# Second layer of a two-layer transformer block in float32: tables loaded through dummy activations, key projection and transposes moved behind other products, output group with the feed-forward part first

## The chip, the cores and the metric

The kernel runs on one core of a Trainium2 chip. The time is the device time of one execution in microseconds. The kernel before took 926.78 us in the median of 3 runs (913.06, 926.78 and 931.07). Profiles are of one further execution.

## The reference, cut to what matters

The input is 4 batches of 1024 tokens with 128 channels, float32. Each of two layers normalises the tokens and adds an attention part and a feed-forward part, both of the same normalised tokens. Layer 0's attention is softmax attention with 16 query heads. Layer 1's is a causal linear attention with 64 heads of 2 channels, where a softmax over 2 channels is a sigmoid of their difference:

```python
q = heads(x @ Wq.T + bq); k = heads(x @ Wk.T + bk); v = heads(x @ Wv.T + bv)
be = jnp.exp(beta)
q = jax.nn.softmax(be * q, axis=-1)
k = jax.nn.softmax(be * k, axis=-1)
kv = jnp.cumsum(jnp.einsum('zsD,zsd->zsDd', k, v), axis=1)
kn = jnp.cumsum(k, axis=1)
num = jnp.einsum('zsD,zsDd->zsd', q, kv)
den = jnp.sum(q * kn, axis=-1, keepdims=True)
out = num / den                       # then @ Wo.T + bo
...
h = jax.nn.silu(gate) * up            # 384 hidden channels, three blocks of 128
x = x + attention(xn) + h @ w_down.T
```

## The kernel before

The program is written for each engine by hand: every engine has its own list of instructions, which it works off in order, and semaphores tie the lists together. Nothing is scheduled by a tool. Layer 0 and its softmax attention fill the first 749 us; the change touches that part in one instruction only (the memset of a small tile). What follows is layer 1, in the functions called `mix(b)`, one on each engine, for the batches b = 0 to 3. A batch is two halves of 512 tokens, `tc` = 0 and 1; c = 2b+tc counts the halves.

TensorE (`mix` at L1280). `qkv` makes query, value and key products of a half, each 128x512 (L1242, L1244, L1246). Query and key share bank 0 of PSUM, so the key product waits until ScalarE has read the query twice. `project_ctx` (L1128) is layer 0's output product for the next batch. `pair_sums` (L1253) adds denominators over the two channels of a head. `gates_and_ups` makes three pairs of gate and up products (L1064) into two banks, which ScalarE frees. `project` is the output group: for each of four token tiles three small products of the hidden channels (L1270) and one of attention's result (L1272), 16 in all, into bank 7, which VectorE's `add_y1` reads. `turn_xn1` transposes the normalised tokens of the next batch (L1045), 4 tiles into each of two banks. A float32 product shows as two records in the trace.

ScalarE (`mix` at L785). For each half: four sigmoids (L791, L793 of the query, L797, L799 of the key), then for each of three blocks silu of the gate (L697) and a copy of the up product (L699), each into one of two slots, which GpSimd frees. In the second half `std1` (L742) takes a square root after the sigmoids; after the last block follow `normalise1` (L748), 8 activations that normalise the next batch's tokens, and `take_xnT1` (L754), two copies of the transposed tokens. Sigmoid, silu and square root are in different tables; where the function changes, the compiler puts a table load ahead of the activation. Where an activation waits for two semaphores, the load carries the first of the two waits.

VectorE (`mix` at L1018). `add_proj` (L945) adds layer 0's attention to the residual of the next batch; for its first half it waits until GpSimd has added the bias to the tokens it is to overwrite (`bias_x1`, L649). `statistics` and `normalise` make mean and deviation. `linear_attention` multiplies value by key sigmoids (L971, two products) and makes three running sums (L980). `divide` takes the reciprocal of the denominator (L993) and multiplies (L997); its result is attention's, and the output group waits for it. `add_y1` (L1004) adds the output group to the residual.

GpSimd (`mix` at L653). `hidden` multiplies silu by up for three blocks (L603), `combine` makes the denominator's product (L639) after the first running sum and the numerator (`weigh`, L311 twice and L313 once), `bias_x1` ends the batch.

The transposed tokens are in `xnT`, and layer 1 uses the same 1024 columns for each batch. The last results of layer 0's attention pass through the columns behind them (`ctx_in`, `rec_in`, `ctx_n`).

## Time and profile before

| | |
|---|---|
| runs | 913.06, 926.78, 931.07 us |
| the profiled execution | 910.82 us |
| its span, first to last instruction | 909.0 us |
| its mean granted TensorE clock | 0.968 of full |
| busy over the span | TensorE 92%, VectorE 80%, ScalarE 78%, GpSimd 20% |

The profile shows for each engine when an instruction ran, how long its engine stood idle before it, and which instruction released it. The shares over the whole span are set by layer 0. For layer 1 one reads stretches of the trace.

### The profile page before, as it was taken

What the parts mean: (1) busy time and instruction counts of PE and PEld (TensorE: products, weight loads), DVE (VectorE), ACT (ScalarE), POOL (GpSimd) and SP (SyncE); (2) the same over time, 40 slices, a digit from 0 to 9 for tenths busy, and PEclk for the clock granted to TensorE, in tenths of its full rate; (3) what the DMA queues carried; (4) which work ended last, traced back from release to release, by engine and by line L of the source; (5) the groups of instructions that cost most, each with busy time, mean ns of one, the idle gap of its engine ahead of it and who ended that gap; (6) DMA issues with size and microseconds to landing.
All of it is one profiled execution on the core that took longest, in us unless ns stands there. A gap on an engine that the chain in (4) does not pass through costs nothing.

```text
span 909.0 us, 17502 instructions
## 1 busy us (share of the span) xinstructions
PE 834.2 (92%) x7041; PEld 281.4 (31%) x7041; DVE 724.6 (80%) x838; ACT 709.8 (78%) x1283; POOL 183.8 (20%) x181
## 2 busy tenths in 40 slices
PE   1999999999999999999999999999999897788786
PEld 1444443222222222222222222222222223444444
DVE  5645676999999999999999999999994006575565
ACT  1744336999999999999999999999998897565650
POOL 6166660000010010010001001001001005465642
PEclk9999996999999999999999999999999699898998
DMA  6063113123121231223212312123021102010001
GB/s 169 10 125 70 47 42 61 23 46 67 29 70 36 66 75 35 48 69 58 49 36 58 77 30 70 35 64 88 2 48 56 42 1 73 0 36 23 13 12 35
DMA packets 38361, 45.33 MB, mean 50 GB/s; under 512 B 12948, under 2 KB 27812, under 8 KB 36744
## 3 DMA queue, kind: packets, MB, share of 16 engines
q1 hardware_dynamic: 35016, 42.50, 20.7%
q10 hardware_dynamic: 2784, 1.58, 0.7%
q8 instruction: 55, 0.90, 0.5%
q0 software_dynamic: 480, 0.14, 0.1%
q14 instruction: 26, 0.21, 0.1%
HBM read 26.10 MB, written 13.63 MB: 44 GB/s over the span
## 4 chain that ended last, share of the span: by engine, by line
PE 85%; ACT 8%; DVE 3%; issue 1%; DMA 1%; SPq 1%; POOL 0%; DVEq 0%; ACTq 0%
PE ps L1189 32%; PE ps L1175 29%; PE ps L1064 8%; PE ps L1154 5%; PE ps L1081 3%; PE ps L1270 3%; ACT probs L773 2%; ACT qa L748 1%; ACT L697 1%; DMA xres<-_attn_hidden_states_dram 1%; PE ps L1246 1%; PE ps L1272 1%; ACT arena L697 1%; PE ps L1253 1%; PE ps L1242 1%
## 5 line engine op out<-in xcount | busy, mean ns | idle before, releaser
L888 DVE TENSOR_REDUCE negmax<-ps 128x1 f32<-128x1024 f32 x512 | 585.6, 1210 | 48.9 <-PE ps L1154 48.9
L773 ACT ACTIVATE probs<-ps 128x512 f32<-128x512 f32 x1024 | 549.1, 595 | 34.6 <-PE ps L1175 12.9
L1189 PE MATMUL ps<-probs,v_st 128*32 128x256 f32 x4096 | 330.7, 395 | 10.3 <-ACT probs L773 10.3
L1175 PE MATMUL ps<-qb,kb 50*128 50x512 bf16 x1024 | 315.1, 386 | 4.4 <-ACT probs L773 3.6
L1154 PE MATMUL ps<-ka,qa 48*128 48x512 bf16 x1024 | 312.1, 384 | 1.3 <-DVE negmax L888 1.3
L1189 PEld LDWEIGHTS ps<-probs,v_st 128*32 128x32 f32 x4096 | 81.0, 108 | 227.8 <-ACT probs L773 214.6
L1175 PEld LDWEIGHTS ps<-qb,kb 50*128 50x128 bf16 x1024 | 63.7, 93 | 221.7 <-ACT probs L773 209.4
L1064 PE MATMUL ps<-xnT,wT 128*128 128x512 f32 x192 | 96.3, 622 | 13.3 <-ACT arena L697 11.1
L603 POOL TENSOR_TENSOR arena<-arena 128x512 f32<-128x512 f32 x48 | 61.2, 1275 | 152.5 <-ACT arena L699 151.7
L321 POOL CAST nm_parts<-nm_turned 128x32 bf16<-128x32 f32 x15 | 3.1, 209 | 435.0 <-DVE nm_turned L896 435.0
L1154 PEld LDWEIGHTS ps<-ka,qa 48*128 48x128 bf16 x1024 | 58.6, 94 | 25.6 <-DVE negmax L888 18.1
L1064 PEld LDWEIGHTS ps<-xnT,wT 128*128 128x128 f32 x192 | 33.3, 194 | 55.9 <-issue 27.2
L697 ACT ACTIVATE arena<-ps 128x512 f32<-128x512 f32 x48 | 28.7, 598 | 26.9 <-PE ps L1064 25.0
L699 ACT COPY arena<-ps 128x512 f32<-128x512 f32 x48 | 28.1, 585 | 17.2 <-PE ps L1064 17.0
L909 DVE RECIPROCAL rsum<-sums 128x64 f32<-128x64 f32 x8 | 4.3, 540 | 45.0 <-DMA sums<-c_scr 45.0
L623 POOL TENSOR_TENSOR xnT<-xnT 64x1024 f32<-64x1024 f32 x8 | 18.8, 2352 | 100.1 <-DMA xnT<-r_scr 100.1
L722 ACT COPY arena<-ps 128x512 f32<-128x512 f32 x8 | 4.7, 585 | 36.2 <-PE ps L1081 36.2
L945 DVE TENSOR_TENSOR arena<-xres,ps 128x512 f32<-128x512 f32 x8 | 5.5, 688 | 33.4 <-PE ps L1128 33.3
L993 DVE RECIPROCAL arena<-ps 128x512 f32<-128x512 f32 x8 | 26.8, 3344 | 4.5 <-PE ps L1253 4.5
L1081 PE MATMUL ps<-wT,arena 128*128 128x128 f32 x192 | 30.2, 306 | 0.0
L1270 PE MATMUL ps<-wT,arena 128*128 128x128 f32 x192 | 28.4, 286 | 1.3 <-DVE arena L1004 1.3
L1081 PEld LDWEIGHTS ps<-wT,arena 128*128 128x128 f32 x192 | 25.6, 208 | 10.6 <-issue 10.6
(115 smaller groups left out, 482.3 us busy)
## 6 DMA issues: line engine op xcount, KB each, us to landing
qa<-q_near SPq DMA_DIRECT2D x16, 256.0 KB, 4.2
qb<-q_near SPq DMA_DIRECT2D x16, 256.0 KB, 4.3
v_st<-arena SPq DMA_DIRECT2D x16, 256.0 KB, 4.1
c_scr<-ctx_raw SPq DMA_DIRECT2D x16, 256.0 KB, 2.0
xres<-_attn_hidden_states_dram SPq DMA_DIRECT2D x8, 256.0 KB, 6.4
q_near<-arena SPq DMA_DIRECT2D x32, 64.0 KB
q_far<-arena SPq DMA_DIRECT2D x32, 64.0 KB
qa<-q_far SPq DMA_DIRECT2D x16, 128.0 KB, 4.2
```

The source lines that it names most:

```text
L603: nc.gpsimd.tensor_tensor(hid[:, tc, k, :], act_g[:, slot, :], up[:, slot, :], ALU.mult).then_inc(h_ready[layer], 1)
L697: nc.scalar.activation(act_g[:, slot, :], src, ACT.Silu).then_inc(gu_taken[layer], 1)
L699: nc.scalar.copy(up[:, slot, :], src).then_inc(gu_taken[layer], 1)
L773: nc.scalar.activation(probs[:, g % 2, k, :], ps[:, b_bank(g, k), :], ACT.Exp).then_inc(exp_done, 1)
L888: nc.vector.tensor_reduce(negmax[:, par, h, tt:tt + 1], ps[:, slot:slot + 2, :], AX.XY, ALU.max, negate=True).then_inc(max_taken, 1)
L993: nc.vector.reciprocal(p4[:, tc, :], ps[:, DEN_BANK, :]).then_inc(rden_ready, 1)
L1064: nc.tensor.matmul(ps[:, gu_bank(layer, at), :], wT[:, (W_GATE, W_UP)[r][layer] + k, :], rhs, start=True, stop=True).then_inc(gu_done[laye ...
L1081: last = nc.tensor.matmul(ps[:, 7, t * D:(t + 1) * D], hid0[:, (c - 1) % 2, k, t * P:(t + 1) * P], wT[:, W_DOWN[0] + k, :], start=(k == 0) ...
L1154: mm = nc.tensor.matmul(ps[:, 2 * (pos % 2) + half, :], qa[rows, par, h, tt * P:(tt + 1) * P], ka[rows, par, half * CH:(half + 1) * CH], s ...
L1175: nc.tensor.matmul(ps[:, b_bank(g, k), :], kb[rows, par, kt * P:(kt + 1) * P], qb[rows, par, 4 * slot + k, :], start=True, stop=True).then ...
L1189: last = nc.tensor.matmul(ps[32 * q:32 * q + 32, 7, cols], v_st[:, par, kt, slot, :], probs[:, g % 2, q, cols], start=(u_g == 0 and half = ...
L1270: nc.tensor.matmul(dst, hid1[:, tc, k, n * P:(n + 1) * P], wT[:, W_DOWN[1] + k, :], start=(k == 0), stop=False)
```

## The change

The diff, without unchanged functions:

```diff
+        table = sb("table", [P, 1])
...
+        def xnT1(b, n):
+            at = b % 2 * T + n * CH
+            return xnT[:, at:at + CH]
...
-            def combine(b, tc):
+            def den_product(b, tc):
                 c = 2 * b + tc
                 pool.wait_ge(scans, 3 * c + 1)
...
+            def numerator(b, tc):
+                c = 2 * b + tc
                 pool.wait_ge(scans, 3 * c + 3)
...
                 for tc in range(2):
+                    if not (is_last(b) and tc == 1):
+                        den_product(b, tc)
                     hidden(1, 2 * b + tc, tc, silu1, up1, hid1)
-                    combine(b, tc)
+                    numerator(b, tc)
...
             def take_xnT1(b):
+                if b == 1:
+                    act.wait_ge(ctx_n_ready, PAIRS)
...
+            def load_table(func):
+                nc.scalar.activation(table[:, :], table[:, :], func)
...
+            load_table(ACT.Sigmoid)
...
                     if tc == 1 and not is_last(b):
                         std1(b + 1)
+                    load_table(ACT.Silu)
                     for k in range(BLK):
+                        if tc == 1 and not is_last(b) and k == 2:
+                            take_xnT1(b + 1)
                         silu_and_up(1, BLK * c + k, BLK * tc + k, silu1, up1)
-                if not is_last(b):
-                    normalise1(b + 1)
-                    take_xnT1(b + 1)
+                        if tc == 1 and not is_last(b) and k == 0:
+                            normalise1(b + 1)
+                    if not (is_last(b) and tc == 1):
+                        load_table(ACT.Sigmoid)
...
-                linear_attention(b, 1)
+                products(b, 1)
+                if not is_last(b):
+                    normalise(b + 1)
+                running_sums(b, 1)
                 if is_last(b):
                     last_den()
-                else:
-                    normalise(b + 1)
...
                 pe.wait_ge(h_ready[1], BLK * (c + 1))
-                pe.wait_ge(attn_ready, c + 1)
                 wait(pe, x_added[1], c)
                 for n in range(TPC):
-                    dst = ps[:, 7, n * D:(n + 1) * D]
                     for k in range(BLK):
-                        nc.tensor.matmul(dst, hid1[:, tc, k, n * P:(n + 1) * P], wT[:, W_DOWN[1] + k, :],
-                                         start=(k == 0), stop=False)
-                    last = nc.tensor.matmul(dst, attn[:, tc, n * P:(n + 1) * P], wT[:, W_O1, :],
-                                            start=False, stop=True)
+                        nc.tensor.matmul(ps[:, 7, n * D:(n + 1) * D], hid1[:, tc, k, n * P:(n + 1) * P],
+                                         wT[:, W_DOWN[1] + k, :], start=(n == 0 and k == 0), stop=False,
+                                         skip_group_check=True)
+                pe.wait_ge(attn_ready, c + 1)
+                for n in range(TPC):
+                    last = nc.tensor.matmul(ps[:, 7, n * D:(n + 1) * D], attn[:, tc, n * P:(n + 1) * P], wT[:, W_O1, :],
+                                            start=False, stop=(n == TPC - 1), skip_group_check=True)
...
-                qkv(b, 0)
+                qv(b, 0)
                 if not is_last(b):
                     project_ctx(b + 1, 0)
                 if not is_first(b):
                     pair_sums(b - 1, 1)
+                key(b, 0)
+                if not is_first(b):
                     project(b - 1, 0)
                 gates_and_ups(b, 0)
+                qv(b, 1)
                 if not is_last(b):
                     project_ctx(b + 1, 1)
-                qkv(b, 1)
+                pair_sums(b, 0)
+                key(b, 1)
                 if not is_first(b):
                     project(b - 1, 1)
                 gates_and_ups(b, 1, range(TPC))
-                pair_sums(b, 0)
-                gates_and_ups(b, 1, range(TPC, 2 * BLK))
                 if not is_last(b):
                     for n in range(2):
                         turn_xn1(b + 1, n)
+                gates_and_ups(b, 1, range(TPC, 2 * BLK))
```

`qkv` is split into `qv` and `key`, `linear_attention` into `products` and `running_sums`, `combine` into `den_product` and `numerator`. The transposed tokens of layer 1 lie in two places by turns (`xnT1`), and for batch 1 ScalarE first waits until GpSimd has read what lay there. A dummy activation of one column follows wherever a table is to be loaded.

TensorE from the second pair of gates in the second half of batch 1 into batch 2, before (L1064 gates and ups, L1253 pair sums, L1045 transposes, L1242, L1244 and L1246 query, value and key, L1128 context, L1270 and L1272 the output group's start):

```order
L1064 MATMUL ps<-xnT,wT 128x512 x4
L1253 MATMUL ps<-arena,pair 128x512
L1064 MATMUL ps<-xnT,wT 128x512 x2
L1045 MATMUL ps<-ident,qa 128x128 x8
L1242 MATMUL ps<-xnT,wT 128x512
L1244 MATMUL ps<-xnT,wT 128x512
L1246 MATMUL ps<-xnT,wT 128x512
```

and after (L1090 gates and ups, L1071 transposes, L1267, L1269 and L1274 query, value and key, L1154 context, L1281 pair sums, L1296 and L1301 the output group):

```order
L1090 MATMUL ps<-xnT,wT 128x512 x4
L1071 MATMUL ps<-ident,qa 128x128 x8
L1090 MATMUL ps<-xnT,wT 128x512 x2
L1267 MATMUL ps<-xnT,wT 128x512
L1269 MATMUL ps<-xnT,wT 128x512
L1154 MATMUL ps<-wT,qa 128x128 x4
L1281 MATMUL ps<-arena,pair 128x512
L1274 MATMUL ps<-xnT,wT 128x512
L1296 MATMUL ps<-wT,arena 128x128 x12
L1301 MATMUL ps<-wT,arena 128x128 x4
```

The transposes moved ahead of the last pair of gates, the key product behind context and pair sums, and the pair sums of a batch's first half from among its second half's gates to the place ahead of the second key.

ScalarE in the same place, with the semaphores that each instruction waits for, before (L742 square root, L697 and L699 silu and copy, L748 normalise, L754 copies of the transposed tokens, L791 the query's first sigmoid):

```order
L742 ACT_TABLE_LOAD
L742 ACTIVATE rstd<-vare 128x8 [waits ln_step]
L697 ACT_TABLE_LOAD [waits gu_done1]
L697 ACTIVATE arena<-ps 128x512 [waits h_ready1]
...
L748 ACTIVATE qa<-arena,nmr,rstd 128x128 [waits x1_turned,ln_step]
L748 ACTIVATE qa<-arena,nmr,rstd 128x128 x7
L754 COPY xnT<-ps 128x512 [waits x1_turned] x2
L791 ACT_TABLE_LOAD [waits num_step]
L791 ACTIVATE arena<-ps,cols 128x512 [waits qk1_done]
```

and after (L752 square root, L771 dummy, L707 and L709 silu and copy, L758 normalise, L766 copies; batch 0's, where the first copy has the one more wait):

```order
L752 ACT_TABLE_LOAD
L752 ACTIVATE rstd<-vare 128x8 [waits ln_step]
L771 ACT_TABLE_LOAD
L771 ACTIVATE table<-table 128x1
L707 ACTIVATE arena<-ps 128x512 [waits gu_done1,h_ready1]
L709 COPY arena<-ps 128x512 [waits gu_done1]
L758 ACTIVATE qa<-arena,nmr,rstd 128x128 [waits x1_turned,ln_step]
L758 ACTIVATE qa<-arena,nmr,rstd 128x128 x7
L707 ACTIVATE arena<-ps 128x512 [waits gu_done1,h_ready1]
L709 COPY arena<-ps 128x512 [waits gu_done1]
L766 COPY xnT<-ps 128x512 [waits x1_turned,ctx_n_ready]
L766 COPY xnT<-ps 128x512 [waits x1_turned]
```

The silu load no longer waits for the gate product, and the normalisation and the copies moved from behind all three blocks to between them.

## Rows read from the trace of the kernel before

**Rows 1.** Windows, layer 1 by batch: length, each engine's busy time, TensorE clock, DMA.

```profile
749.10:782.50 33.40, 23.91 (x62) 10.41 (x63) 20.21 (x38) 23.44 (x37) 17.95 (x14) 0.90 0.17 50
782.50:820.30 37.80, 31.35 (x128) 17.92 (x128) 24.95 (x40) 23.39 (x37) 20.80 (x17) 0.91 0.09 28
820.30:857.80 37.50, 30.54 (x129) 17.37 (x129) 24.82 (x40) 23.36 (x37) 19.96 (x17) 0.95 0.05 15
857.80:909.00 51.20, 38.91 (x170) 24.34 (x170) 26.80 (x21) 17.75 (x24) 21.70 (x17) 0.90 0.07 21
```

**Rows 2.** Timeline, turn to batch 2: start, duration, instruction, idle before it and releaser.

```profile
815.30 3.18 ACT L748 ACTIVATE qa<-arena,nmr,rstd 128x128 f32<-128x128 f32 x8
...
816.71 1.72 POOL L639 TENSOR_TENSOR arena<-arena 128x512 f32<-128x512 f32 x1
817.00 1.11 PE L1045 MATMUL ps<-ident,qa 128*128 128x128 f32 x4 [2.22 <-ACT qa L748]
...
818.38 2.49 POOL L311 TENSOR_TENSOR arena<-arena 128x512 f32<-128x512 f32 x2
...
820.33 2.07 PE L1242 MATMUL ps<-xnT,wT 128*128 128x512 f32 x2 [0.68 <-ACT xnT L754]
...
822.17 2.49 POOL L649 TENSOR_TENSOR xres<-arena,bo_b 128x512 f32<-128x512 f32 x2
...
826.09 0.69 DVE L945 TENSOR_TENSOR arena<-xres,ps 128x512 f32<-128x512 f32 x1 [8.20 <-PE ps L1128]
826.65 0.83 PE L1270 MATMUL ps<-wT,arena 128*128 128x128 f32 x6
...
830.22 1.88 PE L1064 MATMUL ps<-xnT,wT 128*128 128x512 f32 x4
831.33 1.28 ACT L697 ACT_TABLE_LOAD   x1 [4.78 <-PE ps L1064]
...
832.62 0.60 ACT L697 ACTIVATE arena<-ps 128x512 f32<-128x512 f32 x1
...
833.27 3.86 PE L1064 MATMUL ps<-xnT,wT 128*128 128x512 f32 x8 [1.17 <-ACT arena L697]
```

**Rows 3.** Timeline, second half of batch 2.

```profile
837.77 1.28 ACT L791 ACT_TABLE_LOAD   x1
...
837.86 1.02 PE L1242 MATMUL ps<-xnT,wT 128*128 128x512 f32 x2
838.06 0.69 DVE L945 TENSOR_TENSOR arena<-xres,ps 128x512 f32<-128x512 f32 x1 [1.45 <-PE ps L1128]
...
839.07 0.78 ACT L791 ACTIVATE arena<-ps,cols 128x512 f32<-128x512 f32 x1
...
840.57 1.12 PE L1246 MATMUL ps<-xnT,wT 128*128 128x512 f32 x2 [0.83 <-ACT arena L793]
841.13 0.44 DVE L958 TENSOR_SCALAR vare<-mv 128x8 f32<-128x8 f32 x1
```

**Rows 4.** Windows of TensorE: length, busy time, granted clock, DMA.

```profile
817.00:823.50 6.50, 5.40 (x12) 0.50 0.13 40
824.00:852.00 28.00, 24.84 (x116) 1.00 0.04 10
```

**Rows 5.** Groups of instructions in layer 1: busy us, mean ns, idle before.

```profile
L980 DVE TENSOR_TENSOR_SCAN arena<-ps,arena 128x512 f32<-128x512 f32 x24 | 28.3, 1236 | 0.3
L993 DVE RECIPROCAL arena<-ps 128x512 f32<-128x512 f32 x8 | 26.8, 3344 | 4.5 <-PE ps L1253 4.5
...
L971 DVE SCALAR_TENSOR_TENSOR arena<-ps,cols,arena 128x512 f32<-128x512 f32 x16 | 11.3, 744 | 19.5 <-ACT arena L799 19.5
...
L742 ACT ACTIVATE rstd<-vare 128x8 f32<-128x8 f32 x3 | 0.6, 208 | 0.0
```

**Rows 6.** Timeline of the last batch: its first half's reciprocal, the last output group.

```profile
889.06 3.34 DVE L993 RECIPROCAL arena<-ps 128x512 f32<-128x512 f32 x1
...
901.57 0.91 PE L1270 MATMUL ps<-wT,arena 128*128 128x128 f32 x6 [0.97 <-DVE arena L1004]
```

More of the change, by code:

```diff
@@ L1020, in mix @@
                     add_proj(b + 1, 0)
-                linear_attention(b, 0)
+                products(b, 0)
+                running_sums(b, 0)
                 if not is_first(b):
```

27 lines of the change are left out of this document (15 added, 12 removed).

## The prediction

> **What bounds the kernel now.** Read the busy time by stretch first. The second layer is the last 160 us of the 909.0 us span, one batch after another, and the products of a batch (here "S" is the start of its query product) are 37.8 and 37.5 us apart in the middle [rows 1]. In those stretches TensorE is busy 31 us, VectorE 25, ScalarE 23, GpSimd 20: no engine is full, so what counts is where TensorE stands still. The change touches nothing before 749 us, so the first 749 us stay.
>
> Then the timeline, from the end of one batch to the middle of the next [rows 2]. After its last gate TensorE waits 2.22 us for the normalised tokens, transposes as ScalarE delivers (eight activations, 3.18 us), waits 0.68 us for the copies, and only then issues the query product. From the end of the gates (817.00-2.22=814.78) to the query product's start at 820.33 that is 5.5 us. In its two half-speed products (2.07 us for a pair of records against 1.02 [rows 3]) the pause costs more: the granted clock is 0.50, the 1.2 GHz level, for 6.5 us around it [rows 4]. Next, before the feed-forward chain of each half, TensorE waits 1.17 us: ScalarE had stood 4.78 us, and yet loaded the silu table (1.28 us) only when the first gate was there, since the load carries the gate's wait. Sigmoid's load does not: it ran before the query product was done [rows 3]. Last, TensorE waits 0.83 us with the key product for the query's sigmoids, since both use bank 0 [rows 3].
>
> **The change, by walking the queues.** Times are in us after S; prices are rows of before. One 512-wide product is 0.86 (two records, 1.02 [rows 3], less the 0.16 by which neighbours overlap); an output group of 16 small ones is 3.57 (826.65 to 830.22), the context product of 4 a quarter of it, 0.89; three gate-and-up pairs on two banks 1.88+1.88+1.72=5.48 (the row of 3.86 at 833.27 holds two pairs, paced by silu; the last pair has only its own issue) [rows 2]. A product's result is read 1.23 after its start.
>
> Second half first, G being its first gate. Silu is ready (its table loaded right after the square root), so the 1.17 us is gone; silu and copy of block 0 end at G+2.67, eight normalisations of 3.18 follow to 5.86, block 1 to 6.9, two copies of the turned tokens to 8.0. TensorE: two pairs to G+3.6, idle 0.77 until the fourth normalised tile (1.70 after the first, as 817.00 stands to 815.30 [rows 2]), transpose 0.55 (half of 1.11 at half clock), idle 1.0, transpose 0.55, third pair to G+8.18. The copies are done by then, and double buffering lets them be, so the next S is G+8.18: the transposes are hidden, but only partly, since ScalarE's eight activations now stand in front of block 1.
>
> First half of a batch. The last batch's third pair has its second product issued at S-0.86; its result is there 1.23 later and copied in 0.58, so ScalarE is busy to S+0.95. Then come sigmoid's table 1.28 and its dummy 0.2 (nearest row: 208 ns for 8 columns; bounds nothing and 0.6, a 512-wide silu; I take 0.2 as the sizes are nearest) [rows 2, 5] and two sigmoids, 1.45: key at S+3.98. There are 16 dummies and as many table loads as before; only what stands on a path to a key or a first gate counts. In front of it now stand query, value, context and pair sums, 3.47 together: 0.51 idle. The move pays 0.8 at most and gives most of it back to the table that comes later than before. Key to 4.84, output group to 8.41, six gates to 13.89.
>
> What is new is on GpSimd. Its block 2 multiplication starts at S+0.95 too: 1.25 (half of 2.49), three weighings 3.79 (818.38 to 822.17), bias 2.49 [rows 2], done at S+8.5. VectorE's first instruction of the batch waits for that bias. Before, the bias ended at 822.17+2.49=824.66 and VectorE waited for a product until 826.09, [8.20 <-PE] [rows 2]; now the bias is the later one, by over 5 us. So: add 0.69 to S+9.3, two products of 0.74 to 10.7, three scans of 1.24 to 14.25 [rows 5]. The denominator product now stands ahead of the gates' multiplication on GpSimd and waits for the first scan: it runs 12.0 to 13.3, and block 0's multiplication, on which silu of block 2 waits, follows to 14.6. Silu 2 is 1.2 late, ScalarE ends at 15.7, table, dummy and sigmoids to 18.7. VectorE's reciprocal (3.34) runs to 17.65 [rows 5], and the pair sums, now before the key, wait for it: TensorE idles 16.5 to 17.65, then 0.25 more for the sigmoids. Key 18.75 to 19.6, output group to 23.2=G. VectorE's add and statistics (838.06 to 841.57, 3.5 us [rows 3]) end at 22.6, the square root's table is already loaded, silu's is ready at 24.4, and the first gate's result is due at G+1.23: no wait. Next S=23.2+8.18=31.4.
>
> The same by terms: 29.46 of issue and transposing gaps (six products 5.16, context 1.78, pair sums 1.72, output groups 7.14, gates 5.48 and 8.18) plus 0.51, 1.15 and 0.25 of new waits is 31.4, against 37.8 and 37.5: **12.5 us** for the two middle batches. VectorE ends such a batch at about S+33.4, before the next group needs it at S+36.2, so it does not bind.
>
> Batch 0: silu's load was never late in its first half, and the dummies add 0.2 each to that chain; the denominator holds GpSimd, key of the second half is 0.9 late (764.6). Its silu waits for statistics, square root and silu tables until 770.3, TensorE idles 3.7 and restarts at half clock, about as before; what remains is the turn, and the walk puts S of batch 1 at 778.7, not at 782.5 [rows 1]: **3.8**. Last batch: no bias and no statistics. Key 3.98, group, gates to 13.9, second key 17.8, its sigmoids to 20.5, products, scans, the denominator of VectorE (1.5) and so the reciprocal at S+27.1. Before it stood at 889.06, S+31.3 [rows 6]; the 19.9 us after it stay: **4.2**.
>
> **Output group, feed-forward first: zero.** Beside attention's result the group waits for its bank, freed by VectorE's addition of the previous group. That stands in VectorE's queue behind the reciprocal and division that make attention's result, so the 12 products can't start earlier than before. Only batch 0's first group has no such wait, and it is reached late. The last group's start is that addition too, 0.97 after TensorE fell idle [rows 6]. If it did work, at most the last 12 of 16 products, 2.7 us; below nothing only if the single accumulation group cost time, which no row suggests.
>
> Gross 12.5+3.8+4.2=20.5. **Clock:** where TensorE's long pauses were the clock fell [rows 2, 4]; after the single 1.17 us pause it did not (1.00 from 824 to 852) [rows 4]. The new turn has pauses of 0.77 and 1.0 with a transpose between: between these cases. Bounds: nothing, or two products (1.7) to one whole 6.5 us stretch at half (3.2) in each of three turns, so 0 to 10. I take 2, since the pauses are nearer the 1.17 than the 2.22. The Trainium skill (TensorE: Matmul & The Clock Gate, Part 4: PE-mode transpose) says that a transpose doesn't count as busy for the gate; by that rule pauses and transposes would be one pause of 2.9, and rival 2 would hold. No row here separates a transpose from a pause.
>
> The Trainium skill (ScalarE: Activation LUTs, "What ACT_TABLE_LOAD costs") gives a table switch 1283 ns plus a 1380 ns drain. The row has the 1283 (1.28), and the next activation starts 0.01 after it (831.33+1.28 to 832.62) [rows 2], so the trace disagrees on the drain. With it the sigmoid table would push each key 1.4 us further, 10 us in all.
>
> Net gain 18.5: 909.0 becomes 890.5 of span, 910.82 becomes 892.3 for an execution like the profiled one. The runs shown lie at 913.06, 926.78 and 931.07; against their median I get 926.8-18.5=**908.3**.
>
> **Rivals.** (1) GpSimd's ring binds: bias, VectorE's add, scan, denominator, block 0, silu 2. For it: it is closed once per batch and already late by 2 us in my walk. Against: TensorE's pauses hide part. If its eight GpSimd operations took 1.7 each, as one beside VectorE did (the 1.72 at 816.71 [rows 2]), not 1.25, the ring would be 3.6 longer, in three batches 11: gain about 8, 919. (2) The clock falls in each of the three turns after the pauses of 0.77 and 1.0, and the next query and value products cost 1.7 more, as the 2.07 against 1.02 shows [rows 2, 3]: 20.5-5.1=15.4, 911.4. For it: TensorE works 0.55 of 2.3 us there. Against: it had just worked, and the pauses that went before a fall were longer. (3) The clock stays full and the waits that I walked into (0.51, 1.15, 0.25 in three batches) overlap better than I think: gain 25, 902. (4) Slower: the pauses of the turn pull the clock down and the small waits hold it there, as half speed feeds itself. Place: from the turn through keys and groups. A batch has 28 us of products at full clock. The gain is gone once 20.5 us of them run at half that did not before; with 14 in each of the middle batches it is 926.8-20.5+28=934. Against: with 0.83 and 1.17 waits the clock held 1.00 for 28 us [rows 4]. (5) The change does not do what it says: for the output group I expect that; for the tables it would need the load to keep its wait, and the order shows it without one.
>
> **Chances.** Forecast (gain 17 to 24) 0.45; clock falling in each turn (12 to 17) 0.18; GpSimd's ring (under 12) 0.2; more than 24 0.13; slower 0.04. Faster by over 2% (about what a measurement of this kernel tells from no change; 18.5 us) takes three quarters of the forecast and the fourth case, 0.47; within 2% 0.51; slower 0.02. The range goes from the lowest run shown less 23 to the median less 8: 890 to 919.
>
> **What would show it.** Right: silu tables with no wait ahead of them, no 1.17 us gap at the second gate, S apart by 31 to 32, transposes between gates with two gaps near 1 us, VectorE's first add released by GpSimd at S+8.5, pair sums of the second half waiting for the reciprocal, output groups still starting at attention's result. Wrong: S apart by 34 or more, half clock through a group, or groups starting before the division.

## The result, and the profile after

The changed kernel takes 887.43 us in the median of 4 runs (886.66 to 889.0), against 919.92 (912.58 to 931.07) for the kernel before on the same chip: **faster**, ratio 0.973 with a 95% interval of 0.972 to 0.975. Most kernels here have shorter and longer executions, some 15 us apart in layer 0 (layer 1 then starts near 765 us, not near 750); ratios compare the shorter ones alone, and batches can be compared in either. The profiled execution took 888.11 us with a span of 886.3, so 22.7 less than before.

By batch of layer 1, the windows of the changed kernel (length, then PE, PEld, DVE, ACT and POOL busy, TensorE clock, DMA) that answer to [rows 1]:

```profile
750.50:777.80 27.30, 20.69 (x62) 9.53 (x63) 19.10 (x37) 22.54 (x39) 14.74 (x11) 1.00 0.19 61
777.80:808.70 30.90, 28.69 (x129) 16.83 (x128) 22.67 (x39) 23.72 (x41) 20.35 (x16) 1.00 0.09 26
808.70:840.00 31.30, 28.73 (x130) 16.87 (x129) 23.87 (x41) 23.76 (x41) 20.71 (x16) 1.00 0.06 18
840.00:886.30 46.30, 37.38 (x171) 23.91 (x169) 29.21 (x24) 19.22 (x30) 25.04 (x19) 0.93 0.10 29
```

Layer 1 went from 159.9 us to 135.8: 6.1 less in batch 0, 6.9 and 6.2 in the middle ones, 4.9 in the last. It began 1.4 us later (750.50). Kernels below that differ from the changed one only inside layer 1 begin it between 748.7 and 752.2, so the 1.4 need not be the change's. So 24.1 in layer 1 are 22.7 in the span. TensorE's busy time fell too (31.35 to 28.69 in batch 1): what had run at half clock ran at full.

The turn from batch 1 to batch 2 and what follows, from the timeline of the changed kernel (start, duration, instruction, idle before it and releaser), beside [rows 2, 3]:

```profile
800.41 1.28 ACT L771 ACT_TABLE_LOAD   x1
800.78 3.75 PE L1090 MATMUL ps<-xnT,wT 128*128 128x512 f32 x8
803.18 3.18 ACT L758 ACTIVATE qa<-arena,nmr,rstd 128x128 f32<-128x128 f32 x8
804.88 0.66 PE L1071 MATMUL ps<-ident,qa 128*128 128x128 f32 x4 [0.35 <-ACT qa L758]
806.42 0.66 PE L1071 MATMUL ps<-ident,qa 128*128 128x128 f32 x4 [0.88 <-ACT qa L758]
806.91 1.97 PE L1090 MATMUL ps<-xnT,wT 128*128 128x512 f32 x4
808.72 1.02 PE L1267 MATMUL ps<-xnT,wT 128*128 128x512 f32 x2
809.59 1.65 POOL L608 TENSOR_TENSOR arena<-arena 128x512 f32<-128x512 f32 x1 [0.91 <-ACT arena L709]
812.41 1.12 PE L1274 MATMUL ps<-xnT,wT 128*128 128x512 f32 x2
814.99 2.49 POOL L657 TENSOR_TENSOR xres<-arena,bo_b 128x512 f32<-128x512 f32 x2
817.57 0.69 DVE L966 TENSOR_TENSOR arena<-xres,ps 128x512 f32<-128x512 f32 x1 [6.87 <-POOL xres L657]
822.41 1.02 PE L1267 MATMUL ps<-xnT,wT 128*128 128x512 f32 x2
823.44 0.60 ACT L707 ACTIVATE arena<-ps 128x512 f32<-128x512 f32 x1 [2.12 <-POOL arena L608]
826.46 1.10 PE L1281 MATMUL ps<-arena,pair 128*128 128x512 f32 x2 [1.28 <-DVE arena L1017]
827.41 1.13 PE L1274 MATMUL ps<-xnT,wT 128*128 128x512 f32 x2
```

The reader sees: silu's table (800.41) is loaded before the gate product has begun, and four gate and up products follow without a pause. The turn has pauses of 0.35 and 0.88 us in place of 2.22, 0.43 and 0.68, and the query's pair of records takes 1.02, not 2.07. The new wait is the last rows': VectorE's first addition is released by GpSimd's bias, 8.85 us after the batch's start, and the pair sums wait 1.28 us for its reciprocal (0.92 in batch 1).

TensorE's clock, in windows of the changed kernel (length, busy, granted clock, DMA), against [rows 4]:

```profile
752.00:869.00 117.00, 102.21 (x420) 1.00 0.10 28
871.00:877.00 6.00, 5.82 (x27) 0.55 0.15 44
```

and the end of the last batch, against [rows 6] and, as the first line here, the last pair sums of the kernel before:

```profile
892.55 2.04 PE L1253 MATMUL ps<-arena,pair 128*128 128x512 f32 x2 [3.35 <-DVE arena L993]
...
866.26 3.35 DVE L1017 RECIPROCAL arena<-ps 128x512 f32<-128x512 f32 x1
869.76 2.04 PE L1281 MATMUL ps<-arena,pair 128*128 128x512 f32 x2 [2.25 <-DVE arena L1017]
871.98 5.04 PE L1296 MATMUL ps<-wT,arena 128*128 128x128 f32 x24 [0.18 <-DVE arena L1028]
878.88 2.92 PE L1296 MATMUL ps<-wT,arena 128*128 128x128 f32 x24 [0.97 <-DVE arena L1028]
```

The clock is full for 117 us and falls once, after the pause of 2.25 us ahead of the last pair sums: 24 records take 5.04 us there and 2.92 later. The kernel before had that pause too, 3.35 us long. The groups of instructions in layer 1 (busy us, mean ns, idle before), first the pair sums of the kernel before, then the changed kernel, against [rows 5]:

```profile
L1253 PE MATMUL ps<-arena,pair 128*128 128x512 f32 x16 | 10.1, 718 | 3.3 <-DVE arena L993 3.3
...
L1017 DVE RECIPROCAL arena<-ps 128x512 f32<-128x512 f32 x8 | 26.7, 3337 | 0.0
L1281 PE MATMUL ps<-arena,pair 128*128 128x512 f32 x16 | 9.3, 668 | 4.5 <-DVE arena L1017 4.5
L966 DVE TENSOR_TENSOR arena<-xres,ps 128x512 f32<-128x512 f32 x6 | 4.1, 683 | 17.7 <-POOL xres L657 14.6 <-PE ps L1154 3.0
```

VectorE's work did not become cheaper (reciprocals 26.8 and 26.7 us); TensorE's did only where half clock became full. What moved is who waits: the reciprocal no longer waits for pair sums (4.5 before, 0.0 now). The pair sums wait for reciprocals in the middle batches too now (0.92 and 1.28) and less at the end (2.25 for 3.35): 4.5 in all for 3.3.

### The profile page after: what moved, and what is told of

Same layout as the page of the kernel before. It is cut to its first block, busy times and chain, and to the rows that moved or that the text cites. A ratio compares the mean times of both kernels' runs of the same rounds, so it can differ in the third digit from the quotient of the medians.

```text
span 886.3 us, 17519 instructions
## 1 busy us (share of the span) xinstructions
PE 825.3 (93%) x7041; PEld 278.7 (31%) x7041; DVE 722.7 (82%) x839; ACT 711.3 (80%) x1299; POOL 184.4 (21%) x181
## 4 chain that ended last, share of the span: by engine, by line
PE 82%; ACT 6%; DVE 6%; POOL 2%; issue 2%; DMA 1%; SPq 0%; DVEq 0%; POOLq 0%; ACTq 0%
PE ps L1215 33%; PE ps L1201 30%; PE ps L1090 7%; PE ps L1180 5%; PE ps L1107 3%; PE ps L1296 2%; ACT probs L789 2%; DMA xres<-_attn_hidden_states_dram 1%; ACT qa L758 1%; DVE arena L1017 1%; DVE arena L1004 1%; PE ps L1274 1%; DVE probs L866 1%; POOL xres L657 1%; POOL arena L316 1%
## 5 line engine op out<-in xcount | busy, mean ns | idle before, releaser
L789 ACT ACTIVATE probs<-ps 128x512 f32<-128x512 f32 x1024 | 549.1, 595 | 34.6 <-PE ps L1201 12.9
L1090 PE MATMUL ps<-xnT,wT 128*128 128x512 f32 x192 | 93.7, 612 | 7.4 <-ACT arena L707 5.2
L1180 PEld LDWEIGHTS ps<-ka,qa 48*128 48x128 bf16 x1024 | 58.6, 94 | 25.6 <-DVE negmax L909 18.1
L707 ACT ACTIVATE arena<-ps 128x512 f32<-128x512 f32 x48 | 28.6, 597 | 26.2 <-PE ps L1090 21.9
L1090 PEld LDWEIGHTS ps<-xnT,wT 128*128 128x128 f32 x192 | 32.2, 189 | 47.5 <-issue 22.0
L709 ACT COPY arena<-ps 128x512 f32<-128x512 f32 x48 | 28.1, 585 | 16.3 <-PE ps L1090 15.9
L1107 PE MATMUL ps<-wT,arena 128*128 128x128 f32 x192 | 30.2, 306 | 0.0
L1107 PEld LDWEIGHTS ps<-wT,arena 128*128 128x128 f32 x192 | 25.6, 208 | 10.6 <-issue 10.6
L1004 DVE TENSOR_TENSOR_SCAN arena<-ps,arena 128x512 f32<-128x512 f32 x24 | 28.3, 1236 | 0.2
L1017 DVE RECIPROCAL arena<-ps 128x512 f32<-128x512 f32 x8 | 26.7, 3337 | 0.0
```

The costliest lines, as they stand in the source:

```text
L707: nc.scalar.activation(act_g[:, slot, :], src, ACT.Silu).then_inc(gu_taken[layer], 1)
L709: nc.scalar.copy(up[:, slot, :], src).then_inc(gu_taken[layer], 1)
L789: nc.scalar.activation(probs[:, g % 2, k, :], ps[:, b_bank(g, k), :], ACT.Exp).then_inc(exp_done, 1)
L1004: nc.vector.tensor_tensor_scan(dst[:, tc, :], ps[:, ONES_BANK, :], k[:, tc, :], start, ALU.mult, ALU.add).then_inc(scans, 1)
L1017: nc.vector.reciprocal(p4[:, tc, :], ps[:, DEN_BANK, :]).then_inc(rden_ready, 1)
L1090: nc.tensor.matmul(ps[:, gu_bank(layer, at), :], wT[:, (W_GATE, W_UP)[r][layer] + k, :], rhs, start=True, stop=True).then_inc(gu_done[laye ...
```

## The experiments

Layer 1 by batch, in us, from the starts of the query products in each profile, and the ratio of runs to the kernel before on the same chip. Line numbers differ from kernel to kernel; the tiles tell which instruction it is. Batch 0 holds a term that varies from one execution to the next, whatever the kernel: after the pause of 3.25 or 3.34 us in its second half, four gate and up records took 1.98 us (full clock) in the changed kernel, e3, e4, e5, e8 and e10, 3.78 (half) in the kernel before, e1, e2 and e11, and 2.85 and 2.60 in e9 and e12. Between the ends lie some 1.3 us in the changed kernel and some 2.6 in the kernel before. So the middle and last batches are the safer comparison.

| kernel | batch 0, 1, 2, 3 | layer 1 | ratio (95%) |
|---|---|---|---|
| before | 33.4, 37.8, 37.5, 51.2 | 159.9 | |
| changed | 27.3, 30.9, 31.3, 46.3 | 135.8 | 0.973 (0.972 to 0.975) |
| e1, before with dummies | 35.5, 37.6, 37.6, 49.3 | 160.0 | 1.001 (0.998 to 1.005) |
| e5, before with silu's dummies | 30.8, 35.8, 35.1, 50.2 | 151.9 | none |
| e2, before with the turn | 29.0, 33.8, 33.8, 52.1 | 148.7 | 0.987 (0.986 to 0.989) |
| e3, changed, no dummies | 27.1, 32.1, 32.1, 44.8 | 136.1 | 0.974 (0.971 to 0.977) |
| e4, changed, old group | 27.4, 30.9, 31.2, 46.3 | 135.8 | 0.972 (0.969 to 0.975) |
| e6, changed, key first | 29.1, 33.4, 33.4, 44.7 | 140.5 | 0.980 (0.977 to 0.982) |
| e8, changed, old GpSimd order | 27.5, 32.2, 32.1, 47.6 | 139.4 | 0.979 (0.976 to 0.982) |
| e7, changed, one long pause | 31.1, 34.4, 34.4, 45.8 | 145.7 | 0.984 (0.982 to 0.987) |
| e9, changed, early bias | 27.6, 29.9, 29.8, 46.9 | 134.1 | 0.971 (0.969 to 0.973) |
| e10, changed, second bank | 27.3, 30.8, 31.2, 40.6 | 129.9 | none |
| e11, both | 28.6, 29.9, 29.8, 40.5 | 128.8 | 0.967 (0.965 to 0.969) |
| e12, both, no dummies | 27.5, 31.9, 31.9, 42.6 | 133.9 | 0.973 (0.970 to 0.977) |

### One part at a time on the kernel before

**e1, all dummies.**

```diff
             take_ctx(PAIRS - 1, 1)
+            load_table(ACT.Sigmoid)
...
                         std1(b + 1)
+                    load_table(ACT.Silu)
                     for k in range(BLK):
                         silu_and_up(1, BLK * c + k, BLK * tc + k, silu1, up1)
+                    if not (is_last(b) and tc == 1):
+                        load_table(ACT.Sigmoid)
                 if not is_last(b):
                     normalise1(b + 1)
```

> The kernel before with the sixteen dummy activations alone. Theory (each edit pays what the walk of the queues gives it): the 1.17 us wait at the second gate pair goes in six halves (both of batches 1 to 3), 7.0 us; the first half of batch 0 has none to lose and the second half of batch 0 waits for the square root anyway; dummies of 0.2 delay a key in four second halves and cost 0.4 in batch 0. Net 5 to 6 us faster, a ratio near 0.994, no 1.17 us gap in the rows of batches 1 to 3. Rival (the gap is only moved to the next wait, for a bank or for GpSimd): 0 to 2 us.

Measured: ratio 1.001, nothing. The 1.17 us gaps are gone, and something else took their place. Timeline of e1, the turn to batch 1:

```profile
778.18 1.28 ACT L760 ACT_TABLE_LOAD   x1
779.47 0.20 ACT L760 ACTIVATE table<-table 128x1 f32<-128x1 f32 x1
779.58 3.17 ACT L749 ACTIVATE qa<-arena,nmr,rstd 128x128 f32<-128x128 f32 x8
781.27 0.66 PE L1055 MATMUL ps<-ident,qa 128*128 128x128 f32 x4 [3.73 <-ACT qa L749]
782.81 1.12 PE L1055 MATMUL ps<-ident,qa 128*128 128x128 f32 x4 [0.88 <-ACT qa L749]
784.60 2.07 PE L1252 MATMUL ps<-xnT,wT 128*128 128x512 f32 x2 [0.68 <-ACT xnT L755]
```

Sigmoid's dummy stands ahead of the normalising, and its 1.28 + 0.20 lengthen the pause before the transposes from 2.22 to 3.73 us. In the changed kernel normalising comes earlier, and the same dummy has only the query's sigmoids behind it, which need the table anyway: what a load costs depends on what stands behind it in the queue.

**e5, silu's dummies alone**: as e1 without the two lines for sigmoid.

> The kernel before with the eight silu dummies alone; sigmoid's table is loaded by the compiler where it was. Theory A (the gaps of 1.17 us are worth what they last; the first experiment lost them again because its sigmoid dummies loaded a table in the turn, 1.5 us each, between the gates and the normalising): 6 gaps, 7 us, less dummies of 0.2, 5 to 7 us faster. Theory B (the gaps are slack of VectorE's chain in the last batch, where the reciprocals follow one another, and a TensorE that is ready earlier only waits longer and falls to half clock in the tail): 3 to 5 us faster, with the last batch no shorter than before.

Measured: layer 1 is 8.0 us shorter (2.6, 2.0, 2.4, 1.0 by batch). Batch 0's 2.6 is not the dummies'. It is the clock behind the pause there:

```profile
787.29 1.98 PE L1071 MATMUL ps<-xnT,wT 128*128 128x512 f32 x4 [3.34 <-ACT arena L698]
```

In the kernel before the same records took 3.78 us after 3.25, and its pair sums behind them 1.91 for 1.02 here. The other three batches give 5.4, inside what theory A expected; one whole execution took 905.30 us against a median of 911.15 for the kernel before, 5.9 less. There is no ratio. So silu's dummies are worth some 5.5 us on the kernel before, and in e1 sigmoid's take about as much back. The last batch gave 1.0 of its two gaps' 2.34.

**e2, the turn alone** (transposes ahead of the last gates, normalising and copies between the blocks, two places for the turned tokens, VectorE's `normalise` ahead of the running sums):

```diff
                     for k in range(BLK):
+                        if tc == 1 and not is_last(b) and k == 2:
+                            take_xnT1(b + 1)
                         silu_and_up(1, BLK * c + k, BLK * tc + k, silu1, up1)
-                if not is_last(b):
-                    normalise1(b + 1)
-                    take_xnT1(b + 1)
+                        if tc == 1 and not is_last(b) and k == 0:
+                            normalise1(b + 1)
...
                 pair_sums(b, 0)
-                gates_and_ups(b, 1, range(TPC, 2 * BLK))
                 if not is_last(b):
                     for n in range(2):
                         turn_xn1(b + 1, n)
+                gates_and_ups(b, 1, range(TPC, 2 * BLK))
```

> The kernel before with the turn alone moved: normalising between blocks 0 and 1, transposes before the third gate pair, copies before block 2, tokens in two places by turns. Theory A (the turn's idle shrinks and the clock stays full there): 3 turns at 2.7 us plus 1.7 of the query and value products at full clock, less about 1 us because sigmoid's table now comes late: 10 to 13 us faster. Theory B (the clock still falls at each turn): 5 to 8 us faster, with the query product at 1.8 to 2.1 us for its pair of records.

Measured: ratio 0.987, layer 1 11.2 us shorter, about half of the whole. Timeline of e2, the turn to batch 2:

```profile
809.82 0.66 PE L1052 MATMUL ps<-ident,qa 128*128 128x128 f32 x4 [0.27 <-ACT qa L752]
812.12 1.02 PE L1249 MATMUL ps<-xnT,wT 128*128 128x512 f32 x2
815.72 1.13 PE L1253 MATMUL ps<-xnT,wT 128*128 128x512 f32 x2 [1.72 <-ACT arena L799]
825.05 3.86 PE L1071 MATMUL ps<-xnT,wT 128*128 128x512 f32 x8 [1.17 <-ACT arena L701]
```

The query runs at full clock, and so the key product, unmoved, is 1.72 us too early for the sigmoids. That wait is what moving the key takes away. Where query and value run at half clock, as at the end of e1's fence, they last as long as the sigmoids, and it doesn't show.

### One part taken back from the changed kernel

**e6, the key product where it was.**

```diff
                 qv(b, 0)
+                key(b, 0)
                 if not is_last(b):
...
                     pair_sums(b - 1, 1)
-                key(b, 0)
-                if not is_first(b):
                     project(b - 1, 0)
                 gates_and_ups(b, 0)
                 qv(b, 1)
+                key(b, 1)
```

> The changed kernel with each key product right behind query and value. Theory (walk): the key starts when the query's sigmoids are read, as now, but context and pair sums, 1.75 us, no longer lie in front of it, so TensorE waits 2.2 us instead of 0.5 in each first half and the output group is 1.75 later; in second halves 1 to 1.7 later. 8 to 12 us slower than the changed kernel, 895 to 900. Rival (the key's place matters little, since the sigmoids set it): within 3 us. If pauses of 2.2 us pull the clock down, the key and the group would show half clock and it is slower still.

Measured: layer 1 4.7 us longer than in the changed kernel, by the ratios 5.7 (0.0063 of 912). That is less than the theory's 8 to 12 and more than its rival's 3. Timeline of e6, batch 1, the two keys:

```profile
783.19 1.12 PE L1274 MATMUL ps<-xnT,wT 128*128 128x512 f32 x2 [1.81 <-ACT arena L809]
...
798.63 1.12 PE L1274 MATMUL ps<-xnT,wT 128*128 128x512 f32 x2 [1.81 <-ACT arena L809]
```

Two waits of 1.81 come back where the changed kernel has 0.2 (first key) and 1.0 in batch 1 or 1.4 in batch 2 (pair sums and second key together): 2.4 and 2.0 more by that, 2.5 and 2.1 by the batch. The last batch is 1.6 shorter: its last pair sums idle 0.77, and the clock doesn't fall behind them.

**e8, GpSimd's denominator product behind the three blocks.**

```diff
+                    hidden(1, 2 * b + tc, tc, silu1, up1, hid1)
                     if not (is_last(b) and tc == 1):
                         den_product(b, tc)
-                    hidden(1, 2 * b + tc, tc, silu1, up1, hid1)
                     numerator(b, tc)
```

> The changed kernel with the denominator product behind the three multiplications on GpSimd, as before. Theory (walk): the pair sums now stand ahead of the key on TensorE and would wait for a denominator that comes 1 to 1.3 us later in second halves' successors (pair sums of the next batch) and about 0.5 in first halves; silu of block 2 is no longer held: 2 to 5 us slower than the changed kernel. Rival 1 (GpSimd's order is hidden): the same within 1 us. Rival 2 (holding the gates' multiplication costs more than it gives): faster.

Measured: layer 1 3.6 longer, by the ratios 4.8. Timeline of e8, batch 2, the pair sums:

```profile
815.50 1.13 PE L1281 MATMUL ps<-arena,pair 128*128 128x512 f32 x2 [0.84 <-POOL arena L643]
830.67 1.10 PE L1281 MATMUL ps<-arena,pair 128*128 128x512 f32 x2 [1.54 <-DVE arena L1017]
```

The first pair sums now wait for the denominator product itself. Moving the key had made pair sums part of the chain to it, so the split of `combine` belongs to that move.

**e4, the old output group** (wait for attention's result first, 4 times 3 + 1 products).

```diff
+                pe.wait_ge(attn_ready, c + 1)
                 wait(pe, x_added[1], c)
...
-                pe.wait_ge(attn_ready, c + 1)
-                for n in range(TPC):
```

> The changed kernel with the output group as before, waiting for attention's result first and each tile closed by its own product. Theory (the bank is freed behind the same division in VectorE's queue, so feed-forward first starts nothing earlier): the same time within 0.5 us and output groups that start as in the changed kernel. Rival 1 (feed-forward first hides up to 12 of 16 products where attention is late): 2 to 3 us slower than the changed kernel. Rival 2 (one accumulation group for four tiles costs): faster by some tenths.

Measured: layer 1 within 0.1 us and the ratio within its interval. Feed-forward first changes nothing here. That this is because bank 7 is freed behind the division fits e10 below, but e4 alone doesn't show it.

**e3, the changed kernel without dummies.**

```diff
             take_ctx(PAIRS - 1, 1)
-            load_table(ACT.Sigmoid)
...
-                    load_table(ACT.Silu)
...
-                    if not (is_last(b) and tc == 1):
-                        load_table(ACT.Sigmoid)
```

> The changed kernel without dummy activations, so that silu's table waits for the gate again. Theory: slower than the changed kernel by 1.17 us in seven halves less the dummies on the keys' path (0.2 in seven halves), 6 to 7 us. In the turn the later table delays the normalising as well, so the pause grows to about 1.9 us; if long pauses pull the clock down it may fall there, 5 us more. Rival (the tables are hidden by other waits in the new order): within 2 us of the changed kernel.

Measured: the same time (layer 1 0.3 us longer, the ratio within its interval), as the rival said. Timeline of e3, batch 1 from its first gates, its second query and key, and the end of the last batch:

```profile
805.26 3.86 PE L1085 MATMUL ps<-xnT,wT 128*128 128x512 f32 x8 [1.17 <-ACT arena L707]
808.95 1.02 PE L1262 MATMUL ps<-xnT,wT 128*128 128x512 f32 x2
...
812.55 1.12 PE L1269 MATMUL ps<-xnT,wT 128*128 128x512 f32 x2
...
888.47 1.10 PE L1276 MATMUL ps<-arena,pair 128*128 128x512 f32 x2 [0.34 <-DVE arena L1012]
889.89 2.92 PE L1291 MATMUL ps<-wT,arena 128*128 128x128 f32 x24 [0.33 <-DVE arena L1023]
```

The 1.17 us gap is back, twice a batch, and yet a middle batch is only 0.8 to 1.2 longer. From second query to second key are 3.60 us, not the 5.00 of the changed kernel's batch 2 (822.41 to 827.41) or the 4.65 of its batch 1: TensorE, late by a gap, no longer finds the reciprocal unfinished. In batch 2 the way to the second query is 1.19 longer, that from there to the second key 1.40 shorter, the rest 1.03 longer: 0.8 in all. The last batch gains 1.5: the pause before its last pair sums is 0.34 instead of 2.25, and the group 2.92 instead of 5.04. A faster TensorE had to wait longer for VectorE, and restarted at half clock.

### What the pauses do to the clock

**e7, transposes after the first pair of gates**, so that the same work has one longer pause.

```diff
-                gates_and_ups(b, 1, range(TPC))
+                gates_and_ups(b, 1, range(2))
                 if not is_last(b):
...
-                gates_and_ups(b, 1, range(TPC, 2 * BLK))
+                gates_and_ups(b, 1, range(2, 2 * BLK))
```

> The changed kernel with the transposes behind the first gate pair, not the second: one pause of about 2.6 us ahead of the transposes in place of 0.4 to 0.8, then 0.9 between them as now; the work is the same. Theory A (length of pauses decides; half clock comes after a pause over 2 us near others, as before at 817): the clock falls at the turns, the query product's pair of records takes 1.8 to 2.1 us, and the kernel is 8 to 12 us slower than the changed one. Theory B (the clock does not care about one pause of that length): 4 to 6 us slower from order alone (second pair's gate is read about 1.9 us later in each of three turns), records of the query product at 1.02.

Measured: layer 1 9.9 us longer, by the ratios 10.2, as theory A expected. Timeline of e7, the turn to batch 2:

```profile
824.04 0.66 PE L1071 MATMUL ps<-ident,qa 128*128 128x128 f32 x4 [2.22 <-ACT qa L758]
825.58 0.96 PE L1071 MATMUL ps<-ident,qa 128*128 128x128 f32 x4 [0.88 <-ACT qa L758]
826.34 5.11 PE L1090 MATMUL ps<-xnT,wT 128*128 128x512 f32 x8
```

The pause itself is 1.9 us longer (2.22 for 0.35); the rest of a middle batch's 3.1 to 3.5 is clock: eight gate records take 5.11 where e3's 3.86 and the changed kernel's 3.75 for as many are at full clock. So 0.35 and 0.88 with transposes between leave the clock full in the changed kernel (in batch 0's turn only the 0.88 is there), and 2.22 and 0.88 do not.

### Two theories of what binds now

**e9, GpSimd adds the bias ahead of the second half's numerator.** Theory: the ring from bias through VectorE's addition, scans and reciprocal to the pair sums binds the middle batches.

```diff
                     hidden(1, 2 * b + tc, tc, silu1, up1, hid1)
+                    if tc == 1 and not is_last(b):
+                        bias_x1(b + 1)
                     numerator(b, tc)
...
-                if not is_last(b):
-                    bias_x1(b + 1)
```

> The changed kernel with GpSimd's bias addition for the next batch ahead of the second half's numerator instead of behind it. In the changed kernel VectorE's first instruction of batches 1 and 2 is released by that bias, and the pair sums of the first half wait 1.28 us for VectorE's reciprocal in each. Theory (that ring takes back what the table dummies give in the middle batches): the bias ends 3.8 us earlier, VectorE starts on the key's sigmoids, the 1.28 us wait goes, and S to S of the middle batches falls by 1.0 to 1.3 us each, 2 to 2.6 us in all. Rival (TensorE waits for the sigmoids there anyway, which the later table holds): under 0.5 us each.

Measured: 885.41 us in the median (883.68 at the lowest), middle batches 1.0 and 1.4 shorter. The ratio's interval still overlaps the changed kernel's, since batch 0 and the last batch are 0.3 and 0.6 longer, so the batches carry this reading. Timeline of e9, batch 1:

```profile
798.33 0.69 DVE L966 TENSOR_TENSOR arena<-xres,ps 128x512 f32<-128x512 f32 x1 [4.23 <-POOL xres L657]
809.95 1.02 PE L1281 MATMUL ps<-arena,pair 128*128 128x512 f32 x2
```

VectorE's addition starts 4.67 after the batch's query product (793.66), not 8.85, and the pair sums wait for nothing. The ring was real and worth what the pair sums had waited, 0.92 and 1.28.

**e10, feed-forward first with a bank of its own.** Theory: in the last batch the feed-forward products can fill TensorE's pause if their bank isn't behind the division. The first group goes to bank 3, its 12 products stand ahead of the last pair sums, and the previous group's addition comes before the division.

```diff
+            return 3 if b == B - 1 and tc == 0 else 7
...
+                    add_y1(1, b - 1)
                 divide(b, 0)
-                if not is_first(b):
+                if not is_first(b) and not is_last(b):
                     add_y1(1, b - 1)
...
+            feed_forward(B - 1, 0)
             pair_sums(B - 1, 1)
-            for tc in range(2):
-                project(B - 1, tc)
+            attention_out(B - 1, 0)
+            project(B - 1, 1)
```

> The changed kernel with the last batch's first output group in bank 3, which nothing uses by then, its feed-forward products ahead of the last pair sums, and VectorE's addition that frees bank 7 moved ahead of the last batch's first division. Theory (feed-forward first gave nothing because the bank was freed behind the same division, not because there was nothing to hide): both groups of the last batch then run their 12 products beside the reciprocals, TensorE has no pause of 2.2 us before the pair sums and stays at full clock, and the end comes 4 to 6 us earlier, about 882 to 884 for an execution. Rival (the reciprocal chain sets the end, whatever the products do): under 1 us.

Measured: last batch 40.6 against 46.3 us; two executions took 880.39 (the profiled one) and 881.84 us, and there is no ratio. Timeline of e10, the end:

```profile
865.43 2.84 PE L1303 MATMUL ps<-wT,arena 128*128 128x128 f32 x24
868.44 1.10 PE L1286 MATMUL ps<-arena,pair 128*128 128x512 f32 x2 [0.17 <-DVE arena L1021]
870.38 2.84 PE L1303 MATMUL ps<-wT,arena 128*128 128x128 f32 x24
873.81 1.16 PE L1313 MATMUL ps<-wT,arena 128*128 128x128 f32 x8 [0.59 <-DVE arena L1025]
```

The small products of both groups now run beside the reciprocals, no pause from there on is over 0.6 us, and the clock stays full (1.00 from 838 to 878): 2.84 where 5.04 stood. Bank, order and clock changed together in this run, so their shares of the 5.7 are not told apart.

**e11, both edits.**

> The changed kernel with the two edits of before together: GpSimd adds the bias ahead of the second half's numerator, and the last batch's first output group has a bank of its own with the feed-forward products ahead of the last pair sums. Theory (the two act in different places, the ring of the middle batches and the end of the last batch, so they add): batches of about 27.4, 29.9, 29.9 and 40.5, layer 1 in 127.7 us against 135.8, an execution near 878 and a ratio to the kernel before of 0.963 (0.960 to 0.967). Rival (a faster middle only hands the last batch over with its queues less far ahead, so the last batch gives the 2.4 back): layer 1 in 130 us, as with the second bank alone, an execution near 881, ratio 0.966 to 0.969.

Measured: 879.85 us in the median of 5 (878.12 to 882.11), ratio 0.967. Middle batches 29.9 and 29.8, last 40.5: they add, by the batches. The ratio lies at the edge between the two expectations and doesn't decide between them. The profiled execution was the longest of the five; its batch 0 took 28.6, not 27.4. Timeline of e11, batch 0:

```profile
772.92 3.78 PE L1095 MATMUL ps<-xnT,wT 128*128 128x512 f32 x4 [3.34 <-ACT arena L711]
```

After the same pause of 3.34 us in the same place the changed kernel's four records took 1.98.

**e12, both edits without dummies.**

> The same without any dummy activation, so that each table load again waits with the first gate or with the query. Theory (leaving out the dummies cost the changed kernel nothing because VectorE's ring through GpSimd's bias bound it anyhow; with the bias early, TensorE's order binds and each 1.17 us pause counts): batches 1 and 2 are 2.0 longer each, the last one 1 to 2 longer at its two halves, layer 1 in 132.5 to 134, an execution near 884, ratio 0.969. Rival (what the silu dummies save, sigmoid's dummies take back in front of the keys, whatever the ring does): layer 1 within 1.2 us of the kernel with both edits and the dummies.

Measured: layer 1 133.9, 5.1 over e11, ratio 0.973 for 0.967, 5.9 us by the ratios; the middle batches and the last are 2.0 to 2.1 longer each, and batch 0 is 1.1 shorter, with a faster restart (2.60 for 3.78). The theory holds: dummies that were worth 0.3 us in the changed kernel are worth 5 to 6 once the ring and the tail no longer hide them.

Together: the turn alone gives 11.2 of the 24.1 us (e2). Of the other 12.9, key, GpSimd's order and dummies give back 4.7, 3.6 and 0.3 when taken out one at a time; the rest is not told apart, since the parts lean on one another and batch 0 varies by itself.

## Why the prediction was wrong in its number and mostly right in its steps

The forecast was 908.3 us; 887.4 came out, below the range. The difference of 20.9 has three parts. 16.0 is the base: the gain was taken from the median 926.78, which is one of the longer executions, while the profiled execution on which every duration rests took 910.82. The text named both and chose the one that its sum wasn't made from. 4.2 is the gain, 18.5 forecast and 22.7 measured in the span. 0.7 lies between the profiled execution after and the median. Against the profiled execution the same sum gave 892.3, still 4.9 too long. The range's lower end, 890, started from the lowest run shown, 913.06, and allowed a gain of 23; against that run the gain was 25.6. So the base accounts for most of the miss, and the gain was too small as well.

The 4.2 is 0.6 in the middle batches, 2.3 in batch 0, 0.7 in the last, and 2.0 of clock, less the 1.4 by which layer 1 began later.

The steps of the sum:

- **Middle batches, 12.5.** Measured 13.1. The walk of the queues held nearly everywhere (us after S of batch 2, walked and measured): key 3.98 and 3.69, first gates 8.41 and 8.23, bias done 8.5 and 8.76, second query 13.89 and 13.69, reciprocal's end 17.65 and 17.59, second key 18.75 and 18.69, next S 31.4 and 31.25. The wait of 1.15 for the reciprocal was there with 1.28 (0.92 in batch 1). The 0.51 was 0.2 and the 0.25 was 0.1 (key start less the end of issue before it); the turn's pauses 0.77 and 1.0 were 0.35 and 0.88. A product's result was read 1.17 after its start (812.41 to 813.58), not 1.23. e9 shows the ring that the walk found, and e8 that the denominator product had to stand first in it.
- **Batch 0, 3.8.** Measured 6.1: mis-sized by 2.3. TensorE idled 3.34 (3.7 walked), and the step that failed is "restarts at half clock, about as before": its four records took 1.98. e11 restarted at half clock after the same 3.34 and took 3.78, with batch 0 1.3 longer. So 1.3 of the 2.3 is the clock, a term that one execution can't give: the profiles here have both answers and two between them. The other 1.0 is mostly pauses: 3.34, none and 0.88 for 3.7, 0.77 and 1.0.
- **Last batch, 4.2.** Measured 4.9. The first reciprocal stood at S+26.3, not 27.1; 20.0 followed it, 19.9 walked. These 20 were taken over as they stood, with a pause ahead of the last pair sums and half clock behind it in both kernels (3.35 us before, 2.25 after); e10 shows that nearly 6 of them were to be had.
- **Clock, an allowance of 2 for the turns.** Measured 0: full from 752 to 869. The turn's pauses were nearer the 1.17 case, and shorter than walked. The Trainium skill (TensorE: Matmul & The Clock Gate, Part 4: PE-mode transpose) says that transposes don't count as busy. By that rule the changed turn is one gap from 804.53 to 806.91, and rival 2 expected the clock to fall; the trace shows 1.00 through it. In e7, where the pause ahead of the transposes is 2.22, it fell. In e11 batch 0's transposes follow the gates without a pause (776.49), but the clock had been at half since the pause of 3.34 ahead of those gates. So no run here shows the rule or refutes it.
- **Output group, zero.** Right (e4). The reason given, the bank held until the division is done, fits e10, where the products ran early in a bank of their own; order and clock changed there with the bank, so the reason isn't shown alone.
- **Silu tables.** The load lost its wait and the gaps went, as walked. What the walk didn't ask was what each part is worth alone. "The move pays 0.8 at most", of one key, was too low: e6 puts it at 2.1 to 2.5 for the two keys of a middle batch, and 4.7 over layer 1, since a fast query product makes the old key wait 1.81. The cost was read from a key whose query product came late or ran at half clock.
- **Sigmoid's load.** The drain that the Trainium skill (ScalarE: Activation LUTs, "What ACT_TABLE_LOAD costs") puts behind a load is not seen here either: 778.18 + 1.28 to 779.47 in e1.

Of the rivals, the third came nearest, at a chance of 0.13: the clock stayed full, and 24.1 was gained in layer 1 for its 25. By the span alone, 22.7, the gain lies in the forecast's own 17 to 24. Its "waits overlap better" is half true: those at the keys shrank, the one for the reciprocal stayed. GpSimd's ring did bind, but its eight operations took 1.25 to 1.28 as walked but for one of 1.65 (809.59), not 1.7 each, and it cost 0.9 and 1.3 us in the middle batches.

## What to carry to other kernels

Subtract a gain from the execution that it was read from, and only then ask how that stands to the median. Walk the queues of all engines from one start to the next: that gave every milestone of a middle batch within 0.3 us here, while the worth of single parts came out wrong (0.8 at most for a key's move, over 1 measured; 8 to 12 expected of e6, 4.7 measured; 6 to 7 of e3, 0.3 measured), because the parts cover each other. Before reading a gain off one profile, see whether the clock restarts the same way in all of them. A dummy activation for a table is free only if nothing urgent stands behind it in ScalarE's queue, and it pays in full only once no other ring binds (0.3 us in e3, 5 to 6 in e12). Work that waits for nothing else (feed-forward products) can fill a pause only if its PSUM bank isn't freed by what causes the pause; that is how e4 and e10 read together.

## What the runs showed of the hardware

- A pause of 3.34 us before the same product left the clock at its full level in one execution (1.98 for four records, 2.4 GHz) and at half in another (3.78, 1.2 GHz). In two others it fell while the product ran (e9, granted 0.50 from 788.5 after a start at 787.50; e12). The pauses of 0.35 and 0.88 around transposes never lowered it, nor did single ones of 1.81 (e6); 2.25 before the pair sums, and 2.22 followed by 0.88 (e7), did.
- A pause that pulls the clock down costs more than it lasts: e7's 1.9 us of extra waiting cost 3.1 to 3.5 in a middle batch.
- A dummy activation of one column takes 0.20 us behind its load of 1.28 (e1), and the next activation starts 0.11 after the dummy's start (779.47, 779.58).
